# Decayed attention: first group of heads ahead of the values, scores beside the product of the half before, loads reordered

### What is the reference?

```python
q = einsum('bsd,ed->bse', x, wq)   # 16 heads x 128
k = einsum('bsd,ed->bse', x, wk)   # 4 heads x 128
v = einsum('bsd,ed->bse', x, wv)   # 4 heads x 128
q, k = _rope(q), _rope(k)          # t*cos + rotate_half(t)*sin
scores = einsum('bhid,bhjd->bhij', q, repeat(k, 4)) * diag   # decay mask
o = einsum('bhij,bhje->bhie', scores, repeat(v, 4))
x = _layernorm(x + einsum('bse,de->bsd', o, wo))
...   # five more sublayers
```

### What was edited?

The constants move into the POOL part of the attention's own block, and the block that held them is gone. The loads come in seven parts in another order. In a turn, group 0's five heads are projected ahead of the values; buffers of V and of heads come free by two counters in place of one. Within the groups the heads of g+1 are projected at other places (`HEAD_STEPS`), the second half's attend of group g-1 comes right behind the first scores of group g, and the first half's attend of g right behind the second scores of g. PE waits for the x of a turn by a counter of its own, `xT_loaded`, and for `xv` only ahead of the values.

```diff
@@ -126,6 +126,19 @@
 def tile_of(X, t):
 
     return X[:, ds(t, 1), :].rearrange("p a n -> p (a n)")
+
+
+def constants(nc, pool, shared, ready):
+
+    nc.gpsimd.memset(shared["neg_half"][:], -0.5).then_inc(ready, 1)
+    nc.gpsimd.memset(shared["one"][:], 1.0).then_inc(ready, 1)
+    for n, name in enumerate(("ident", "identb")):
+        m = shared[name]
+        nc.gpsimd.memset(m[:, :], 0.0).then_inc(ready, 1)
+        pool.wait_ge(ready, 2 * n + 3)
+        nc.gpsimd.affine_select(out=m[:, :], in_=m[:, :], compare_op=ALU.not_equal, fill=1.0, base=0,
+                                pattern=[[-1, P]], channel_multiplier=1).then_inc(ready, 1)
+    pool.wait_ge(ready, 6)
 
 
 def pool_copy(nc, dst, src, one):
@@ -195,6 +208,7 @@
 ST_TOK = 512
 STS = TOK // ST_TOK
 ST_TILES = ST_TOK // P
+HEAD_STEPS = (((0,), (1, 2), (3, 4)),) + (((0, 1, 2), (3,), (4,)),) * 2 + (((), (), ()),)
 
 
 def decayed_attention(nc, sb_all, X, aps, cross):
@@ -235,35 +249,43 @@
         op = [pb(f"a_op{i}") for i in range(2)]
         accp = [pb(f"a_accp{i}") for i in range(2)]
 
-        parts = [sem(f"a_ld{n}") for n in range(5)]
-        xv_ready, v_proj_done = sem("a_xv_ready"), sem("a_v_proj_done")
-        proj_full, proj_free = sem("a_proj_full"), sem("a_proj_free")
+        parts = [sem(f"a_ld{n}") for n in range(7)]
+        xv_ready, xT_loaded = sem("a_xv_ready"), sem("a_xT_loaded")
+        proj_full, rope_free, v_free = sem("a_proj_full"), sem("a_rope_free"), sem("a_v_free")
         rot_ready, t_ready, rope_done = sem("a_rot_ready"), sem("a_t_ready"), sem("a_rope_done")
         scores_done, masked = sem("a_scores_done"), sem("a_masked")
         pv_done, og_ready = sem("a_pv_done"), sem("a_og_ready")
         out_done, acc_free = sem("a_out_done"), sem("a_acc_free")
         var_ready, rstd_ready, link_sem = sem("a_var_ready"), sem("a_rstd_ready"), sem("a_link")
+        consts_ready = sem("consts_ready")
         block = ctx.enter_context(nc.Block())
 
         ROPES = HKV + HQ
         PROJS = ST_TILES + ROPES
         HALVES = 2 * HKV
         OUTS = HKV * ST_TILES
+        head_use = lambda g, j: 5 * g + j + (ST_TILES if g else 0)
+        v_use = lambda t: 5 + t
+
+        LOADS = (2, 1, 2, 2, 3, 1, 3)
 
         def wait_part(eng, n):
 
 
-            eng.wait_ge(parts[n], 16 * (2, 4, 2, 2, 3)[n])
+            eng.wait_ge(parts[n], 16 * LOADS[n])
 
         @block.sync
         def _(sp):
             wq_part = lambda g: (wq[:, :, g * GROUP * DH:(g + 1) * GROUP * DH], aps["wqT"][:, :, g * GROUP * DH:(g + 1) * GROUP * DH])
             for n, part in enumerate((
-                    ((xT[:, :, 0:ST_TOK], aps["xT"][:, :, 0:ST_TOK]), (wv[:], aps["wvT"])),
-                    ((wk[:], aps["wkT"]), wq_part(0), (cosT[:], aps["rope0"][0]), (sinT[:], aps["rope0"][1])),
-                    (wq_part(1), (decay[:], aps["decay"])),
-                    (wq_part(2), (wo[:], aps["woT"])),
-                    (wq_part(3), (xT[:, :, ST_TOK:], aps["xT"][:, :, ST_TOK:]), (X[:], aps["x"])))):
+                    ((xT[:, :, 0:ST_TOK], aps["xT"][:, :, 0:ST_TOK]), (wk[:], aps["wkT"])),
+                    (wq_part(0),),
+                    ((cosT[:], aps["rope0"][0]), (sinT[:], aps["rope0"][1])),
+                    ((wv[:], aps["wvT"]), wq_part(1)),
+                    ((decay[:], aps["decay"]), wq_part(2), (wo[:], aps["woT"])),
+                    (wq_part(3),),
+                    ((xT[:, :, ST_TOK:2 * ST_TOK], aps["xT"][:, :, ST_TOK:2 * ST_TOK]), (X[:], aps["x"]),
+                     (xT[:, :, 2 * ST_TOK:], aps["xT"][:, :, 2 * ST_TOK:])))):
                 for dst, src in part:
                     sp.dma_start(dst, src).then_inc(parts[n], 16)
             cross.start(sp)
@@ -278,7 +300,12 @@
 
                 def use_proj(n):
 
-                    pe.wait_ge(proj_free, i * PROJS + (n + 1))
+                    if n < 5 + 3:
+                        pe.wait_ge(rope_free, i * ROPES + (n + 1))
+                    elif n < 5 + ST_TILES + 3:
+                        pe.wait_ge(v_free, i * ST_TILES + (n - 7))
+                    else:
+                        pe.wait_ge(rope_free, i * ROPES + (n - ST_TILES + 1))
                     return proj[n % 3]
 
                 def project_head(n, w, e0):
@@ -291,12 +318,12 @@
 
                 def project_heads(g, heads):
 
-                    wait_part(pe, g + 1)
                     for j in heads:
                         if j == 0:
-                            project_head(ST_TILES + 5 * g, wk, g * DH)
+                            project_head(head_use(g, j), wk, g * DH)
                         else:
-                            project_head(ST_TILES + 5 * g + j, wq, (g * GROUP + j - 1) * DH)
+                            wait_part(pe, (1, 3, 4, 5)[g])
+                            project_head(head_use(g, j), wq, (g * GROUP + j - 1) * DH)
 
                 def scores(g, half):
 
@@ -333,36 +360,38 @@
                                                stop=(g == HKV - 1 and hh == GROUP - 1 and t % 2 == 1))
                     ins.then_inc(out_done, 1)
 
+                pe.wait_ge(xT_loaded, i + 1)
+                project_heads(0, range(5))
+                wait_part(pe, 3)
                 pe.wait_ge(xv_ready, i + 1)
                 for t in range(ST_TILES):
-                    ps = use_proj(t)
+                    ps = use_proj(v_use(t))
                     for kt in range(KT):
                         ins = nc.tensor.matmul(ps[:, :], xv[:, kt, t * P:(t + 1) * P], wv[:, kt, :],
                                                start=(kt == 0), stop=(kt == KT - 1))
                     ins.then_inc(proj_full, 1)
-                project_heads(0, range(5))
                 for g in range(HKV):
-                    if g + 1 < HKV:
-                        project_heads(g + 1, (0, 1))
-                        scores(g, 0)
-                        project_heads(g + 1, (2, 3))
-                        scores(g, 1)
-                        project_heads(g + 1, (4,))
+                    before, between, behind = HEAD_STEPS[g]
+                    project_heads(g + 1, before)
+                    if g + 1 == HKV:
+                        project_out(g - 1, 0)
+                    scores(g, 0)
+                    if g > 0:
+                        attend(g - 1, 1)
+                    project_heads(g + 1, between)
                     if g == 1:
                         pe.wait_ge(acc_free, i * 2 + 2)
-                    if g >= 1:
+                    if 0 < g < HKV - 1:
                         project_out(g - 1, 0)
+                    if g > 0:
                         project_out(g - 1, 1)
-                    if g + 1 == HKV:
-                        scores(g, 0)
+                    scores(g, 1)
+                    attend(g, 0)
+                    project_heads(g + 1, behind)
+                    if g > 0:
                         project_out(g - 1, 2)
-                        scores(g, 1)
-                    attend(g, 0)
-                    if 1 <= g < HKV - 1:
-                        project_out(g - 1, 2)
-                    if g >= 1:
                         project_out(g - 1, 3)
-                    attend(g, 1)
+                attend(HKV - 1, 1)
                 for t in range(ST_TILES):
                     project_out(HKV - 1, t)
 
@@ -380,9 +409,9 @@
                     nc.scalar.copy(rot[0:64, m % 2, :], ps[64:128, :])
                     nc.scalar.copy(rot[64:128, m % 2, :], ps[0:64, :]).then_inc(rot_ready, 1)
 
-                def rotate_group(g):
-                    for j in range(5):
-                        rotate_halves(ST_TILES + 5 * g + j, 5 * g + j)
+                def rotate_heads(g, heads):
+                    for j in heads:
+                        rotate_halves(head_use(g, j), 5 * g + j)
 
                 def keep_output(g, half):
 
@@ -396,20 +425,25 @@
                                                  .rearrange("p (h s) -> p h s", h=GROUP))
                     ins.then_inc(og_ready, 1)
 
+                rotate_heads(0, range(5))
                 for t in range(ST_TILES):
-                    act.wait_ge(proj_full, i * PROJS + (t + 1))
+                    act.wait_ge(proj_full, i * PROJS + (v_use(t) + 1))
                     if t == 0:
                         act.wait_ge(pv_done, i * HALVES + 2)
-                    nc.scalar.copy(V[:, t, :], proj[t % 3][:, :]).then_inc(proj_free, 1)
-                rotate_group(0)
+                    nc.scalar.copy(V[:, t, :], proj[v_use(t) % 3][:, :]).then_inc(v_free, 1)
                 for g in range(HKV):
-                    if g + 1 < HKV:
-                        rotate_group(g + 1)
+                    before, between, behind = HEAD_STEPS[g]
+                    rotate_heads(g + 1, before)
+                    rotate_heads(g + 1, between)
+                    if g > 0:
+                        keep_output(g - 1, 1)
+                    rotate_heads(g + 1, behind)
```

(41 more changed lines are left out.)

### What does the profiler show before the change?

How to read it: one execution, slowest core, us unless ns; L and a number is a source line. 1 busy time by engine, 2 the same in 40 slices (tenths; PEclk the granted TensorE clock), 3 DMA queues, 4 the chain that set the end, 5 groups by cost and what they waited for, 6 DMA issues and landing times. The chain is left out here.

```text
span 1346.9 us, 21512 instructions
## 1 busy us (share of the span) xinstructions
PE 1114.7 (83%) x6866; PEld 657.0 (49%) x6866; DVE 911.2 (68%) x1841; ACT 661.9 (49%) x1319; POOL 545.4 (40%) x512
## 2 busy tenths in 40 slices
PE   6999999999969999999985476775688886079986
PEld 2564563664634454445542255554255555035555
DVE  3436426335237999999996678896477775889661
ACT  3424415334327887887872156564144333345432
POOL 2313304314134545555531577774344554122120
PEclk9999999999968999999997799998799997589999
DMA  8000000000020000000001100000000000000000
GB/s 333 1 1 0 0 0 0 0 0 0 0 113 6 9 8 4 8 8 4 8 1 64 70 1 0 0 1 1 0 1 1 2 1 16 16 16 24 24 16 16
DMA packets 10613, 26.06 MB, mean 19 GB/s; under 512 B 1856, under 2 KB 5056, under 8 KB 9792
## 3 DMA queue, kind: packets, MB, share of 16 engines
q1 hardware_dynamic: 9984, 21.97, 4.5%
q10 hardware_dynamic: 576, 3.41, 0.6%
HBM read 23.28 MB, written 2.10 MB: 19 GB/s over the span
## 5 line engine op out<-in xcount | busy, mean ns | idle before, releaser
L824 DVE TENSOR_REDUCE b_nmax<-b_sp 128x2 f32<-128x512 f32 x256 | 168.8, 682 | 28.9 <-PE b_sp L593 28.0
L733 ACT ACTIVATE b_pt<-b_tp 128x512 f32<-128x512 f32 x256 | 139.1, 596 | 33.1 <-PE b_tp L605 32.7
L445 DVE TENSOR_TENSOR a_t<-a_proj,a_cosT 128x512 f32<-128x512 f32 x80 | 55.1, 688 | 114.7 <-ACT a_rot L381 114.4
L288 PE MATMUL a_proj<-a_xT,a_wq 128*128 x256 | 118.9, 602 | 0.0
L330 PE MATMUL a_accp<-a_wo,a_og 128*128 128x256 f32 x512 | 118.2, 384 | 0.0
L790 POOL TENSOR_TENSOR b_lo_part<-b_hi,b_xlo_rows 128x512 f32<-128x512 bf16 x64 | 67.2, 1050 | 108.9 <-ACT b_hi L718 108.9
L330 PEld LDWEIGHTS a_accp<-a_wo,a_og 128*128 128x128 f32 x512 | 95.3, 190 | 23.6 <-issue 12.0
L421 POOL TENSOR_TENSOR a_qr<-a_t 128x512 f32<-128x512 f32 x64 | 81.1, 1267 | 61.9 <-DVE a_t L446 61.9
L593 PE MATMUL b_sp<-b_qks 32*128 32x256 bf16 x512 | 85.4, 279 | 8.6 <-DVE b_nmax L824 7.4
L380 ACT COPY a_rot<-a_proj 64x512 f32<-64x512 f32 x80 | 46.6, 582 | 83.7 <-PE a_proj L288 81.5
L797 POOL TENSOR_TENSOR b_qks<-b_lo_part,b_xf 128x512 bf16<-128x512 f32 x64 | 81.9, 1280 | 13.3 <-POOL b_lo_part L790 10.5
(11 more groups left out here) (246 smaller groups left out, 2496.1 us busy)
## 6 DMA issues: line engine op xcount, KB each, us to landing
a_wq<-in_wqT SPq DMA_DIRECT2D x4, 512.0 KB, 8.7
a_wo<-in_woT SPq DMA_DIRECT2D x1, 2048.0 KB, 13.7
X<-in_x SPq DMA_DIRECT2D x1, 2048.0 KB, 21.8
b_cs<-in_ctx SPq DMA_DIRECT2D x16, 128.0 KB, 2.2
a_xT<-in_xT SPq DMA_DIRECT2D x1, 1536.0 KB, 17.6
e_v<-in_ctxT SPq DMA_DIRECT2D x6, 256.0 KB, 2.8
out<-X SPq DMA_DIRECT2D x3, 512.0 KB, 2.9
f_zq_in<-in_zq_in SPq DMA_DIRECT2D x1, 1408.0 KB, 7.1
```

The lines of the kernel that those rows point to most:

```text
L288: ins = nc.tensor.matmul(ps[:, :], w[:, kt, e0:e0 + DH], xT[:, kt, ds(i * ST_TOK, ST_TOK)], start=(kt == 0), stop=(kt == KT - 1))
L733: nc.scalar.activation(pt[:, j % 2, hh, :, :].rearrange("p k n -> p (k n)"), tp[hh % 2][:, :], ACT.Exp, scale=float(DC) ** -0.5).then_inc( ...
L824: nc.vector.tensor_reduce(nmax[:, j % 2, n, :], sp_[n % 2][:, :].rearrange("p (q n) -> p q n", q=QT), AX.X, ALU.max, negate=True).then_inc ...
```

### What were the times without the change?

| | before |
|---|---|
| time, median of 3 | 1341.67 us (1339.04 to 1348.74) |
| profiled execution: its own time, its span | 1348.42 us, 1346.9 us |
| busy, share of the span: PE | 1114.7 us, 83% |
| DVE, ACT, POOL | 68%, 49%, 40% |
| PE busy from 55 to 100 us | 45.00 of 45.00 us |
| PE busy from 100 to 130 us | 28.46 of 30.00 us |
| the attention's PE work | from 10.15 us to 377.97 us |
| first PE work of the next sublayer | 387.50 us |

### What did the forecast say?

PE was taken to bound the attention, almost without a gap from 10.15 to 377.97 us. Waits 12.5, switches 4 and start 2.5, less 4 lost at changes of turn, gave 15 us, to 1326 us, between 1317 and 1337.

### What happened to the run time?

Change in run time: -1.2%.

The changed kernel takes 1326.22 us, median of 4 runs (1325.6 to 1327.69), against 1342.34 us for the kernel before (4 runs, 1339.04 to 1348.74). The ratio is 0.9876 with a 95% interval of 0.9838 to 0.9914: some 12 to 22 us less.

What follows compares the result with a forecast made beforehand.

Steps and rivals of the forecast that it cites:

- all code behind the attention unchanged: After the attention: nothing after 378 us is touched, and a gain in the attention goes through to the end whole.
- earlier start: Start of the attention: loads about 1.8 us earlier and no DVE copy of x in PE's way, 2.5 us gained.
- scores wait for the last rope, gone: Once per turn, the first scores' 1.6 us wait for group 0's last rope goes, 6.2 us over four turns.
- second attend waits for the copy, gone: Once per turn, the second attend's 1.6 us wait for ACT's copy goes, 6.3 us over four turns.
- switches between shapes, gone: Inside the turns: pairing removes about six entries into scores per turn, 24 times 0.15 to 0.2, some 4 us.
- heads wait for DVE at a change of turn, new (taken off): Change of turn: PE projects three heads, then waits for DVE's first product, about 1.2 us three times, 4 us lost.
- The strongest way to end slower: Changes of turn: heads wait out DVE's tail and rope chain, some 7 us three times, clock falls: 1346 us; slower 0.05.

### Why was the prediction right?

The way of reckoning held: the forecast summed the waits, switches and losses of the engine that bounds the attention to 15 us, and in the profiles the attention gave 13.7. That the time itself came to within a microsecond, 1326.22 us for a forecast of 1326, is luck: the medians differ by 16.1 us, and 2.4 us of them lie outside the attention's 13.7, which the forecast, holding all code behind the attention unchanged, had no term for. The main cause of the faster time is the new place of the attends (the products with V): the second attend of group 0 no longer waits for ScalarE's copy out of the one pair of PSUM buffers, and five switches between matmul shapes per turn fall away. With the attends put back where they were, a turn takes 91.33 us instead of 88.68, 10.6 of the 13.7 us over four turns, and the whole kernel 1337.27 us. The heads' place ahead of the values gives another 2.1 us, and the earlier start 1.1.

Term by term, from PE's records start to start:

| term | forecast | measured |
|---|---|---|
| scores wait for the last rope, gone | 6.2 us | 4 x 1.61 = 6.4 us |
| second attend waits for the copy, gone | 6.3 us | 4 x 1.65 = 6.6 us |
| switches between shapes, gone | 4 us (24 of 0.15 to 0.2) | 4 x 1.0 = 4.0 us (20 of 0.2) |
| earlier start | 2.5 us | 2.34 - 1.28 = 1.1 us |
| heads wait for DVE at a change of turn, new (taken off) | 3 x 1.2, given as 4 us | 3 x 1.46 = 4.4 us |
| sum | 15 us | 13.7 us (387.50 - 373.77 = 13.7) |

- The waits were rightly read as waits of the engine that bounds the stage. The list of waits, from which the forecast took them, gives a little less than their price, since it measures from a matmul's modelled end.
- The switches: eight output matmuls ahead of scores take 1.92 us where 1.72 (8 x 0.2145) would do. The forecast had 1.75 there, from a record of 7.03 us for 16 value matmuls that take 6.86 start to start. Its 0.2 us for the entry into the scores was the right price, but for a whole run of full-array matmuls between narrow ones (scores on tiles of 128x64, attends on 64x128), and 20 such runs fall away where it counted 24. The Trainium skill says, in "TensorEngine Tiling (Array Packing)", section Key Properties, that changing the tiling mode drains TensorE; the trace agrees that a change costs, at 0.2 us for each such run, but scores followed directly by an attend, which has another tile shape, take the same 1.01 us as scores followed by a full-array matmul.
- The start is the term that was mis-sized: the forecast booked the earlier start whole. PE did begin 2.34 us earlier, but its first matmuls go at 0.86 us each instead of 0.43, before and after. In the kernel before this cost 1.72 us in the first 16 matmuls (8.58 us against 6.86), after it cost 3.00 us in the first 20 (11.58 against 8.58), so that 1.28 us of the earlier start was lost in this pair of profiles. With the constants alone moved, PE began 1.84 us earlier and the next sublayer 1.6. The other 0.5 us of the start come with the first projection no longer waiting for DVE's copy; what the order of the loads adds was not tried alone.
- The loss at a change of turn was foreseen, with its cause (DVE is still at the norm while PE already projects heads), and came out at 1.46 us instead of 1.2: the gap itself is 1.16 us, and 0.3 us more goes in small waits for DVE's next products. It leaves little of the heads' new place: with the values put back in front, a later turn takes 88.84 us instead of 88.68. Projecting the heads ahead of the values pays 1.6 us in the first turn and 0.16 in each later one.
- The strongest way to end slower, PE waiting out all of DVE's tail (some 7 us) with its clock falling in the gap, did not happen: the gap is 1.16 us, and the matmuls behind it go at 0.43 us as before it.

What stays open is the rest of the time. The medians differ by 16.1 us (interval 12 to 22), the attention by 13.7. The part behind the attention, whose code is untouched, took 959.4 us in the profile before, 955.2 with the constants moved alone, 955.8 with the values first, 953.9 with the attends apart and 952.1 after the change. It differs by several us from profile to profile, and 19 runs of the kernel before alone lie between 1338.9 and 1348.2 us. The profile before is also of a slow execution (1348.42 us, 6.1 above the median), and the profile after of one 1.5 us above its own. By PE's first matmul on the tiles `b_`, `c_`, `d_` and `e_` of the code behind the attention, the 7.3 us between the two profiles are 1.1, 3.8, 2.6 and -0.2 us in these four parts. With the values put back in front, whose attention is within 2.2 us of the changed kernel's, the `c_` part took 213.5 us, longer than before (212.4; after 208.5). That speaks for a part that scatters by itself; whether the change takes a little from it as well, these profiles cannot tell.

### What carries over to other kernels?

On a stage that one engine fills, look at each wait of that engine and ask which independent work can stand in it: spreading two products that share one pair of buffers 11 us apart, each right behind scores, took out a wait and five switches a turn, 2.65 us. Work that you take from one place as a cover leaves another place bare: the values had been hiding the norm at each change of turn, and in every turn but the first the wait that their move laid bare (1.46 us) took back nine tenths of the one that it covered (1.61 us). Do not book an earlier start of TensorE whole: its first matmuls ran at half pace, and that cost between 1.7 and 3.0 us in five profiles, a spread of half the 2.34 us that were gained here.

### What did the hardware show?

The slow first matmuls last for no fixed time over these five kernels, and end at no fixed moment. In the profiles they ran at 0.86 us apiece from PE's first matmul at 10.15 us to about 13.6 us (before), from 8.31 to 12.2 (constants moved alone), from 8.51 to 13.2 (values first), from 8.07 to 12.1 (attends apart) and from 7.81 to 13.7 (after), that is for 3.4 to 5.9 us, and PE had done nothing before in any of them. The earliest start has the longest slow stretch and the latest the shortest, but those between are not in order, and each kernel was profiled once, so that it is not shown that an earlier start makes the stretch longer. Twice the time per matmul is what the lower of TensorE's two levels (1.2 and 2.4 GHz) would give, but the granted clock of these stretches reads 1.00 in the windows:

```profile
7.00:9.00 2.00, 1.19 (x2) 0.68 (x3) 0.69 (x1) 0.00 (x0) 0.00 (x0) 1.00 1.07 413
9.00:11.00 2.00, 2.00 (x4) 0.83 (x3) 0.00 (x0) 0.00 (x0) 0.00 (x0) 1.00 1.02 394
```

(The kernel after; window, length, busy time of PE, PE's weight loads, DVE, ACT and POOL, granted clock, share of the DMA engines, GB/s.) So at a start the spacing of the matmuls has to be read, not the clock column. The Trainium skill, "TensorE: Matmul & The Clock Gate", section What's actually happening, says that an idle array begins at 1.2 GHz and that the moment of the rise differs from run to run; the spacing here agrees with the first, and of the second no run here shows more than five moments (12.1 to 13.7 us) of five different kernels.
